# Reordering the start of a fused language-model tower, and moving three late VectorE and GpSimd instructions

**Profiler page.** The page is one execution under the profiler, slowest core; times in us unless marked ns, Lnnn a source line. Parts: engine busy times, 40 slices in busy tenths (PEclk is TensorE's granted clock), DMA queues, the critical chain, the costliest instruction groups (busy, mean ns, idle before and its releaser), DMA issues.

```text
span 1604.5 us, 24997 instructions
## 1 busy us (share of the span) xinstructions
PE 1579.8 (98%) x8000; PEld 1325.4 (83%) x8000; DVE 1086.4 (68%) x1716; ACT 740.5 (46%) x1265; POOL 1001.5 (62%) x1005
## 2 busy tenths in 40 slices
PE   6999999999999999999999999999999999999998
PEld 4877888888888888888888888888778877888887
DVE  6616126566666666666677656677998888787777
ACT  5565344544444446445544653563434444333332
POOL 4004047666766677887677766778776679655552
PEclk9999999999999999999999999999999999999999
DMA  6556522222211121221213212214121111411111
GB/s 196 171 168 193 163 87 76 59 62 60 68 60 56 60 72 62 100 75 60 89 52 97 63 59 63 70 53 145 46 99 53 60 40 46 164 52 49 49 59 65
DMA packets 97406, 133.41 MB, mean 83 GB/s; under 512 B 6145, under 2 KB 45057, under 8 KB 97329
## 3 DMA queue, kind: packets, MB, share of 16 engines
q1 hardware_dynamic: 95472, 127.05, 25.2%
q0 software_dynamic: 1280, 4.33, 0.9%
q10 hardware_dynamic: 576, 1.05, 0.2%
HBM read 100.93 MB, written 31.47 MB: 83 GB/s over the span
## 4 chain that ended last, share of the span: by engine, by line
PE 89%; DVE 5%; POOL 3%; issue 1%; ACT 1%; DMA 1%; ACTq 0%; POOLq 0%; DVEq 0%
PE bank_b L1508 7%; PE bank_b L1510 7%; PE bank_b L1509 7%; PE bank_a L1508 5%; PE bank_a L1510 5%; PE bank_a L1509 5%; PE bank_c L1510 4%; PE bank_c L1508 4%; PE bank_c L1509 4%; PE bank_st L1657 3%; PE bank_st L1509 3%; PE bank_st L1510 2%; PE bank_st L1508 2%; PE bank_kv L1508 2%; PE bank_kv L1509 2%; PE bank_kv L1510 2%
## 5 line engine op out<-in xcount | busy, mean ns | idle before, releaser
L493 POOL TENSOR_TENSOR w_lo<-wsum,w_hi 128x512 fp32r<-128x512 f32 x160 | 215.6, 1348 | 113.9 <-ACT w_hi L766 73.3
L493 POOL TENSOR_TENSOR w_lo<-wraw,w_hi 128x512 fp32r<-128x512 f32 (+1 forms) x160 | 166.6, 1052 | 55.3 <-ACT w_hi L771 33.5
L499 POOL TENSOR_TENSOR wsum<-wraw 128x256 f32<-128x256 f32 x80 | 60.2, 753 | 216.3 <-DMA wraw<-attn_w 157.2
L1508 PE MATMUL bank_b<-xs_hi,w_hi 128*128 128x512 f32 x448 | 175.6, 392 | 1.7 <-DVE u L1272 1.6
L1510 PE MATMUL bank_b<-xs_hi,w_lo 128*128 128x512 f32 x448 | 175.0, 391 | 0.0
L1509 PE MATMUL bank_b<-xs_lo,w_hi 128*128 128x512 f32 x448 | 174.7, 390 | 0.0
L882 ACT CAST o_hi<-o 128x512 fp32r<-128x512 f32 x128 | 78.9, 617 | 141.4 <-DVE o L1421 99.9
L1304 DVE TENSOR_TENSOR o_lo<-o,o_hi 128x512 fp32r<-128x512 f32 x128 | 131.1, 1034 | 1.9 <-ACT o_hi L882 1.4
L766 ACT CAST w_hi<-wsum 128x512 fp32r<-128x512 f32 x80 | 49.8, 623 | 177.7 <-POOL wsum L493 90.5
L493 POOL TENSOR_TENSOR ow_lo<-ow_raw,ow_hi 128x512 fp32r<-128x512 f32 x63 | 89.4, 1419 | 48.2 <-ACT ow_hi L788 48.2
L1508 PE MATMUL bank_c<-xs_hi,w_hi 128*128 128x512 f32 x288 | 112.3, 390 | 0.1
(11 more groups left out here) (345 smaller groups left out, 4534.4 us busy)
## 6 DMA issues: line engine op xcount, KB each, us to landing
wraw<-attn_w SPq DMA_DIRECT2D x48, 512.0 KB, 3.8
v_store<-v_out SPq DMA_DIRECT2D x64, 256.0 KB, 2.3
v_toks<-v_store SPq DMA_DIRECT2D x32, 512.0 KB, 3.6
wraw<-ffn_w SPq DMA_DIRECT2D x32, 512.0 KB, 3.7
ow_raw<-wo SPq DMA_DIRECT2D x32, 256.0 KB, 2.6
ow_raw<-wd SPq DMA_DIRECT2D x32, 256.0 KB, 2.6
v_raw<-v_w SPq DMA_DIRECT2D x28, 256.0 KB, 3.8
tab<-t_store SPq DMA_DIRECT2D x32, 128.5 KB, 3.1
```

Of the source, the lines that this page charges most:

```text
L493: return nc.gpsimd.tensor_tensor(to, x, y, ALU.subtract)
L499: nc.gpsimd.tensor_tensor(wsum[:, 2, :], wraw[:, 1, 0:256], wraw[:, 1, 256:512], ALU.add).then_inc(w_sum, 1)
L1508: nc.tensor.matmul(to, w[0], x[0], start=start, stop=False, skip_group_check=True)
```

**Starting point.**

| | us |
|---|---|
| median of three runs | 1607.54 (1605.81 to 1607.61) |
| the profiled execution's own time | 1606.29 |
| its span in the trace | 1604.5 |
| PE busy / share of the span | 1579.8 / 98% |
| DVE busy | 1086.4 / 68% |
| POOL busy | 1001.5 / 62% |
| ACT busy | 740.5 / 46% |
| PE busy in 0 to 25.45 us | 11.08 |
| PE busy in 25.45 to 100 us | 74.50 of 74.55 |
| one sum of squares on POOL (L538), mean of 64 | 1.31 |

**Task.**

```python
# x: 2048 token ids; D = 512, 16 heads of 128, FFN width 2048
h = W[x] + 2.0 * (lora_A[:, x].T @ lora_B.T)            # embedding rows plus a rank-16 correction
a = layernorm(h)
q, k, v = split(silu(a @ w_qkv.T))                      # per head
o = lightning_attention(q, k, v, slopes)                # blocks of decayed scores plus a running state
o = norm_w * o * rsqrt(mean(o * o, -1) + 1e-6)
h = h + (sigmoid(a @ w_gate.T) * o) @ w_out.T
f = layernorm(h)
out = h + (silu(f @ w_g.T) * (f @ w_u.T)) @ w_down.T
```

**Patch.** The loads of the first value weights are issued by SP, behind the landing of the second gathered tile, instead of by ScalarE at the start. GpSimd issues the first four gathers ahead of the mask of the identity. ScalarE makes the high parts of these weights behind the four tiles of the first block, and takes the normalising of that block, the copy of the next block's lora rows and the high parts in turns. VectorE takes the low parts of two weight slices behind the first root chain (and behind `lora_low(1)`, which now follows that chain), and of two behind the first tile's low part; it adds deltas and takes low parts tile by tile. TensorE transposes two tiles of normalised rows ahead of the delta products and two behind them. Apart from this, GpSimd's second sum of squares in attention slots 15 and 31 moves behind the low output weight of the next slot, and VectorE's `x_sum_of(3, 3)` in FFN slot 12 moves to the end of that slot.

```diff
--- before.py
+++ after.py
@@ -305,6 +305,9 @@
             sp.wait_ge(b_zeroed, 1)
             for row in range(0, PARTS, 32):
                 sp.dma_start(b_raw[row:row + RANK, :], lora_b).then_inc(b_in, DMA)
+            sp.wait_ge(gathered[1], DMA)
+            for x in range(KC):
+                sp.dma_start(v_raw[:, x, :], v_w[0, x]).then_inc(v_loaded_w[x], DMA)
             sp.dma_start(slope[:, :], slopes.broadcast_to([P, HEADS])).then_inc(slope_in, DMA)
             sp.dma_start(normw[:, :], norm_w).then_inc(consts_in, DMA)
 
@@ -577,11 +580,11 @@
                 minus(lo[:, 0, :], raw[:, 0, :], hi[:, 0, :].bitcast(F32))
                 minus(lo[:, 1, :], raw[:, 1, :], hi[:, 1, :].bitcast(F32)).then_inc(x_ready[x], 1)
 
+            pool.wait_ge(idx_in, DMA)
+            gather(0)
             pool.wait_ge(const_step, 2)
             nc.gpsimd.affine_select(out=ident[:, :], in_=ident[:, :], compare_op=ALU.not_equal, fill=1.0, base=0,
                                     pattern=[[-1, P]], channel_multiplier=1).then_inc(const_step, 1)
-            pool.wait_ge(idx_in, DMA)
-            gather(0)
             gather(1)
             gather(2)
             gather(3)
@@ -617,6 +620,7 @@
                 if not isinstance(c.s, int) or c.s >= 2:
                     low_ow(pp.s)
                 if isinstance(c.s, int) and c.s == HEADS:
+                    add_squares(pp, 1)
                     unit_sums(n)
                 low_unit(n, None if late["factors"] is None else lambda: late_factors(late["factors"]))
                 if renew is not None:
@@ -641,7 +645,7 @@
                     minus(xs_lo[:, T4, 1, :], staged(renew % 2, T4)[:, 1, :], xs_hi[:, T4, 1, :].bitcast(F32)
                           ).then_inc(x_ready[T4], 1)
                     minus(xs_lo[:, B22, 1, :], b22[:, 1, :], xs_hi[:, B22, 1, :].bitcast(F32)).then_inc(x_ready[B22], 1)
-                if not c.first:
+                if not c.first and renew is None:
                     add_squares(p, 1)
                 if late["sums"]:
                     rms_factor(0)
@@ -674,6 +678,7 @@
                 if not third:
                     low_ow(c.s - 2 if c.first or c.second else c.s - 1)
                 if c.first:
+                    add_squares(Slot(2 * PAIRS - 1, 0, 1), 1)
                     unit_sums(c.unit + 1)
                 if not (static and j == CHUNKS - 1):
                     if third:
@@ -741,11 +746,11 @@
                 act.wait_ge(delta_done, BT * n)
                 nc.scalar.copy(aT[:, :], (KV if n == 1 else C)[0:PARTS, :]).then_inc(aT_ready, 1)
 
-            def normalise(n):
+            def normalise(n, tiles=range(BT)):
                 act.wait_ge(ln_op, LN_OPS * (n + 1))
                 if n:
                     act.wait_ge(xn_turned, KC * n)
-                for c in range(BT):
+                for c in tiles:
                     nc.scalar.activation(xn_tok[:, c, :], h_in[:, BT * (n % 2) + c, :], ACT.Identity,
                                          scale=rstd[:, c:c + 1], bias=shift[:, c:c + 1]).then_inc(xn_ready, 1)
 
@@ -801,21 +806,20 @@
                     act.wait_ge(xn_lo_done, c + 1)
                     nc.scalar.copy(raws[1][:, :, 0, c * P:(c + 1) * P], four(turn_banks[c][:, :])).then_inc(xn_copied, 1)
 
-            act.wait_ge(const_step, 2)
-            for x in range(KC):
-                act.dma_start(v_raw[:, x, :], v_w[0, x]).then_inc(v_loaded_w[x], DMA)
             act.wait_ge(b_in, 3 * DMA)
             nc.scalar.copy(loraB[:, :], b_raw).then_inc(b_hi_done, 1)
-            for x in range(KC - 1):
-                split_v(x, 0)
             for c in range(BT):
                 first_lora_rows(c)
-                if c == 0:
-                    split_v(KC - 1, 0)
+            for x in range(KC):
+                split_v(x, 0)
             lora_high(1)
+            normalise(0, (0, 1))
             keep_lora_rows(1)
-            normalise(0)
-            xn_high(0)
+            xn_high(0, (0,))
+            normalise(0, (2,))
+            xn_high(0, (1,))
+            normalise(0, (3,))
+            xn_high(0, (2, 3))
             keep_first_raw()
 
             def v_tiles(r, beta, tiles):
@@ -1214,20 +1218,23 @@
             dve.wait_ge(b_hi_done, 1)
             nc.vector.tensor_tensor(loraB[32:64, :], b_raw[32:64, :], loraB[32:64, :].bitcast(F32), ALU.subtract
                                     ).then_inc(b_ready, 1)
-            for x in (0, 1):
-                split_v(x, 0)
             first_lora_low(0)
-            for x in (2, 3):
-                split_v(x, 0)
             for c in range(BT):
                 if c + 1 < BT:
                     first_lora_low(c + 1)
                 add_deltas(0, (TK, O, Y, A), (c,))
                 statistics_early(0, (c,))
+            scale_and_shift(0)
             lora_low(1)
-            scale_and_shift(0)
-            add_deltas(1, v_banks)
-            xn_low(0)
+            for x in (0, 1):
+                split_v(x, 0)
+            add_deltas(1, v_banks, (0,))
+            xn_low(0, (0,))
+            for x in (2, 3):
+                split_v(x, 0)
+            for c in (1, 2, 3):
+                add_deltas(1, v_banks, (c,))
+                xn_low(0, (c,))
             statistics_early(1)
             scale_and_shift(1)
             xn_low(1)
@@ -1450,8 +1457,6 @@
                 if carried is carry_chunk:
                     o_low(c.s - 1, 0)
                 add_x21(u, qq[:, 0, :])
-                if static and half == 0 and j == 12:
-                    x_sum_of(3, 3)
                 if carried is carry_chunk:
                     o_low(c.s - 1, 1)
                 if not c.first and not c.second:
@@ -1490,6 +1495,8 @@
                 if gen is None:
                     o_low(c.s, 0)
                     o_low(c.s, 1)
+                if static and half == 0 and j == 12:
+                    x_sum_of(3, 3)
 
             f_slot(0, 0, f_post(0), carried=lambda y: o_low(y - 1, 1))
             for j in range(1, CHUNKS - 1):
@@ -1536,8 +1543,8 @@
                     nc.tensor.matmul(banks[c][:, :], tile(aT, c), loraB[:, :], start=True, stop=True
                                      ).then_inc(delta_done, 1)
 
-            def turn_xn(n):
-                for c in range(BT):
+            def turn_xn(n, tiles=range(BT)):
+                for c in tiles:
                     pe.wait_ge(xn_ready, BT * n + c + 1)
                     for kc in range(KC):
                         turned = nc.tensor.transpose(tile(turn_banks[c], kc), tile(xn_tok[:, c, :], kc), ident[:, :])
@@ -1549,9 +1556,10 @@
                 first_delta(c)
             pe.wait_ge(h_ready, BT)
             turn_lora_rows(1)
+            turn_xn(0, (0, 1))
             pe.wait_ge(aT_ready, BT + 1)
             deltas(v_banks)
-            turn_xn(0)
+            turn_xn(0, (2, 3))
 
             def v_tile(r, beta, c):
                 k = HT * r + BT * beta + c
```

**After the run.** New time over old: 1.0024, so close to no change.

The change made the kernel slower: 1610.87 us median of 8 runs (1609.46 to 1612.33) against 1606.63 us median of 8 (1605.62 to 1608.25). The ratio is 1.0024, with a 95% interval of 1.0016 to 1.0033, or 3.9 us (2.6 to 5.3). The profiled execution took 1609.99 us, its span is 1608.2 us, and PE was busy for 1581.8 us of it. The forecast of 1606.0 us and its range were missed.

What follows compares the result with a forecast made beforehand. TensorE was taken as busy almost without a gap from about 25 us, so only its start and few later waits count: 1607.5 + 0.7 (start) - 1.3 (sums of squares) - 0.9 (difference) = 1606.0 us, within 1603.2 to 1608.4.

Steps and rivals of the forecast that it cites:

- The step that failed: FFN slot 12: moving the 1.70 us difference at 1295 us to the slot's end returns about 0.9 of a 1.2 us wait.
- going to the next slot: The rest of the 1.2 us wait at the moved difference, beyond the 0.9 us returned, passes to the following slot.
- The start: Up to the first value tiles: TensorE starts them about 1.2 us earlier, waits for second-block rows, and ends 0.7 us later.
- the second chain: Second root chain at the start: ends at 33.1 us, counting 15.4 us from the first chain's end instead of 11.2.
- The first chain: First root chain at the start: ends near 17.7 us instead of 21.22, paced by the four-tile ring of casts, transposes and products.
- The first gathered rows: First gather at the start: 3.6 to 4 us instead of 6.30 with value-weight loads held back, issued 0.4 us sooner.
- The sums of squares: Low output weight waits: moving a 1.3 us GpSimd sum gives back about 0.5 and 0.8 us, 1.3 in the sum.
- The way to a slower kernel that the prediction named: Held-back weight loads collide with remaining gathers, ScalarE holds transposes up by 3 us, late waits reappear: 1611 us; slower chance 0.07.
- Its other half: Part of the 1611 us case: the late waits of TensorE reappear in the next slots; no separate size given.

**Why the prediction was wrong.**

The main cause of the loss is the new place of one VectorE instruction, the difference `x_sum_of(3, 3)` (128x1024) at the end of FFN slot 12: it holds up the sum `u` that follows it, and TensorE waits 2.51 us for that. Put back alone, it brings the changed kernel from 1610.87 to 1607.38 us (ratio to the kernel before 1.0002 instead of 1.0024); moved alone, it makes the kernel before 2.9 us slower (1610.04 us, ratio 1.0018, interval 1.0009 to 1.0028).

- **The step that failed.** The prediction had the move return 0.9 us: the 1.2 us wait for `acc`, less a rest "going to the next slot". The 1.2 us did come back. But the rest was sized at 0.3 us, and it was a new wait of 2.51 us for `u`. At a slot's end VectorE has no slack: the next `u` followed the low parts at once in the kernel before too (1305.34 plus 1.46, then 1306.71). It was ready at 1307.40 us and TensorE's next product into `bank_b`, which reads it, began at 1308.16: 0.76 us to spare, for an instruction of 1.70 us, and TensorE came 1.45 us sooner once the wait for `acc` was gone. These rows stood in the same timeline, and were not followed: what comes right behind the new place, and how long TensorE can do without it. In the two slots behind it TensorE waited for `u` for 0.36 and 0.30 us more (the waits for `u` sum to 4.7 us in 7, from 1.6 in 4), so the move cost about 1.9 us in waits: 3.1 more for `u`, 1.2 less for `acc`. With the difference moved alone, the work from 1280 to 1405 us took 1.95 us longer than before, at full clock.
- **A saving was taken as kept.** VectorE did get free 2.4 us earlier in slot 12. The two low parts then fell beside GpSimd's work and took 3.49 us instead of 1.46, and the difference 2.29 instead of 1.70. The Trainium skill ("SBUF — State Buffer", section "Who interferes with whom") says that a VectorE instruction with two inputs in SBUF contends with a GpSimd instruction that reads SBUF; the rows agree, as both engines slowed together (GpSimd's two low parts went from 2.54 to 3.47 us). That this contention is the cause isn't shown by a run: GpSimd's work was moved in none. With the difference cut to an eighth of its columns it still took 1.36 us, and the wait went from 2.51 to 1.53 us. With it behind the first `u` of the next slot, the wait for `u` was 0.42 us, though the low parts stayed at 3.49.
- **A term that was missing: the clock.** In the trace TensorE's granted clock fell to 1.2 GHz twice, for 3.4 us each (0.66 over 5 us): behind the 2.51 us wait, and at 685 us, behind the 16 small products of the sum of squares. Each costs up to 1.7 us. The prediction had no term for the clock, so it put it at nothing. The mean granted clock was 0.9971 in 8 runs against 0.9993 in 31 of the kernel before, which is 3.5 us; with the difference moved alone it was 0.9985, with start and sums of squares changed and the difference put back 0.9984. So both the difference and the rest of the change seem to take some of it, though it isn't shown how. For the difference alone, 1.9 us in waits and 0.0008 of 1608 us, 1.3 us, by the clock make 3.2 us, where 2.9 were measured. It is not shown that the 2.51 us wait brings a fall: with the difference moved alone the same wait stood in the trace, and the clock stayed full.
- **The fall at 685 us needs no part of the change.** It is in the traces of the changed kernel and of five of the six experiments, among them one that is the kernel before up to 1290 us, and not in that of the kernel before. The 31 runs of the kernel before had a mean clock of 1.0 in 12 (1606.3 us in the mean) and 0.999 in 17 (1607.7 us), so it loses it in some executions too. The 16 small products stand there in every kernel. What decides it, and whether the change makes it more frequent, was not tried.
- **The start.** The prediction had it end 0.7 us later, by an earlier first value tile and a wait for the second block's rows behind a later second chain. This was right in kind in the one trace of the changed kernel: the value tiles began at 24.10 us instead of 25.48, but the fourth was 0.98 us later, the second chain at 33.39 us where 33.1 had been forecast, and a wait of 1.68 us. But the size is not shown: with the start as it was before, the fourth value tile began at 36.53 and 36.14 us in two other traces, against 35.85 in the one of the kernel before and 36.83 in that of the changed one. What the forecast left out is the clock: in two of the five traces with the reordered start it fell behind that wait (of 2.02 and 1.82 us), and in none of the three with the old start. Alone, the start gave a ratio of 1.0003 (0.9993 to 1.0012). The first chain was forecast for 17.7 us and ended at 18.60. The first gathered rows were ready as forecast, at 6.3 us, and their low part at 6.78, but the identity that TensorE transposes with was made behind four gathers and ready at 8.05, so the first transpose ran at 8.10. The diff showed that, and the prediction did not count it.
- **The sums of squares.** The forecast of 1.3 us, by 0.5 and 0.8 us waits for a low output weight behind a 1.3 us sum, fits: those waits measured 0.60 and 0.81 us and are gone, and alone, the move is 1.6 us faster (ratio 0.9990), with an interval of 0.9980 to 0.9999 that reaches almost to no gain.
- **The way to a slower kernel that the prediction named**, weight loads that collide with the gathers, did not come: the reordered start alone took 1607.40 us against 1607.22. Its other half, late waits that reappear in the next slot, did. That its 1611 us is near the time measured is in part luck, since it took two things that did not come and left out the clock.

**What to carry to other kernels.**

An instruction moved off one wait must be priced at its new place: find the instruction behind it, who waits for that one, and how long it can be late. "The end of the slot" is no free place when the engine goes on without a gap, and time won on VectorE is kept only if what follows does not then run beside GpSimd's reads. In a kernel that is bound by TensorE, small moves may shift how often its clock falls; compare the mean granted clock of all runs before a difference of a few us is put down to waits alone.

**What the runs showed of the hardware that was not expected.**

- A VectorE difference of 128x128 with two SBUF inputs took 1.36 us beside GpSimd's subtractions, and one of 128x1024 took 2.29 us at the same place and 1.70 us at others; low parts of 128x512 took 0.69 us each with GpSimd idle and 1.78 us beside it. So beside GpSimd the length of a short instruction is set only in part by its columns.
- TensorE's clock is not the same from run to run of one kernel: full in 12 of 31 runs, 0.999 in 17, 0.998 in 2. In the traces, it fell for 3.4 us behind a wait of 2.51 us once and did not another time, and fell behind waits of 2.0 and 1.8 us at the start but not behind 1.68 or 1.4. The Trainium skill ("TensorE: Matmul & The Clock Gate", section "What's actually happening") has the gate follow how busy TensorE has been of late; the falls agree in that they stand behind waits or very small products, but these runs show no length of wait that decides it, and behind the 16 small products near 683 us the clock fell in six of the eight traces and stayed full in two.
